# Typed edge scores joined by predicated copy, and two softmax tiles shifted by GpSimd

### Which function is being tuned?

```python
A = (adj != 0)
for i in range(3):                                   # layer 0
    m = einsum('bnd,de->bne', h, weight[i])
    h = gru(einsum('bst,bsd->btd', A, m), h)
x = layernorm(x + h)
...
logits = leaky_relu(s_src[:, :, None, :] + s_dst[:, None, :, :], 0.2)      # layer 1, 4 heads
probs = softmax(where(adj[..., None] == 1, logits, NEG_INF), axis=2)
x = layernorm(x + einsum('bijh,bjhc->bihc', probs, f))
...
e0, e1, e2, e3 = (leaky_relu(einsum('bid,bjd->bij', x * a, x), 0.2) for a in (a0, a1, a2, a3))   # layer 2
alpha = where(adj == 1, e0, NEG_INF)
alpha = where(adj == 2, e1, alpha)
alpha = where(adj == 3, e2, alpha)
alpha = where(adj == 4, e3, alpha)
x = layernorm(x + matmul(softmax(alpha, -1), x))
...
att = softmax(where(adj > 0, leaky_relu(f_i[:, :, None] + f_j[:, None, :], 0.2), NEG), 2)         # layer 3
x = layernorm(x + einsum('bij,bjo->bio', att, h))
```

### What does the change do?

The scores of edge types 2 to 4 no longer get a mask matmul. VectorE makes an int16 tile per type in place of the bf16 mask, and joins the scores by `copy_predicated` under it in place of the maximum. For softmax tiles 0 and 1, GpSimd subtracts the row maxima from the scores in SBUF before the transpose, and the four matmuls with the negative maxima are left out. The lists of all four engines are new, with ages up to 6 where they went to 4. Four semaphores (`masks_ready`, `edge_ready`, `sub_ready` and those of the first norm) count over all slots, and the tile `x13` becomes `x1` and `x3`, where GpSimd's bias and residual now go as well.

```diff
-ON_PE = (0, 1, 2, 3, 4, 5)
+ON_POOL = (0, 1)
...
 POOL_ORDER = [
-    (3, "scale_x", 3), (2, "bias", 0), (2, "residual", 0), (2, "deviation", 1), (3, "deviation", 2),
-    (2, "scale_x", 1), (2, "scale_x", 2), (4, "deviation", 3), (0, "deviation", 0),
+    (3, "deviation", 2), (2, "scale_x", 1), (2, "scale_x", 2), (4, "deviation", 3), (0, "deviation", 0),
+    (2, "scale_x", 3), (0, "bias", 0), (1, "residual", 0), (0, "subtract", 0), (1, "deviation", 1),
+    (0, "subtract", 1),
 ]
 ACT_ORDER = [
...
+    (4, "exponential", 4), (2, "scale", 1), (6, "normalise", 3), (5, "exponential", 5), (2, "exponential", 0),
+    (2, "scale", 2), (3, "normalise", 1),
 ]
 PE_ORDER = [
...
+    (6, "mix", 2), (3, "transpose_p", 1), (3, "scores", 3), (4, "transpose", 1), (3, "transpose_p", 2),
+    (4, "edge_scores", 0), (4, "edge_scores", 1), (5, "transpose", 2), (4, "edge_scores", 2), (5, "values", 1),
...
+    (4, "mix", 1), (5, "transpose_p", 5), (2, "transpose_p", 0), (2, "scores", 2),
 ]
-OLDEST = 4
+OLDEST = 6
...
-        mask = sb("mask", [P, NZ, K + 1, W], BF16)
+        mask = sb("mask", [P, NZ, 2, W], BF16)
+        of_type = sb("of_type", [P, NZ, K - 1, W], I16)
...
                 elif name == "masks":
...
-                    for k in range(K):
-                        V.tensor_scalar(mask[:, Z, k, :], typ_in[:, Z, :], float(k + 1), 1.0, ALU.is_equal, ALU.subtract)
-                    V.tensor_scalar(mask[:, Z, K, :], typ_in[:, Z, :], 0.0, 1.0, ALU.is_gt,
-                                    ALU.subtract).then_inc(masks_ready[Z], 1)
+                    for k in range(1, K):
+                        V.tensor_scalar(of_type[:, Z, k - 1, :], typ_in[:, Z, :], float(k + 1), None, ALU.is_equal)
+                    V.tensor_scalar(mask[:, Z, 0, :], typ_in[:, Z, :], 1.0, 1.0, ALU.is_equal, ALU.subtract)
+                    V.tensor_scalar(mask[:, Z, 1, :], typ_in[:, Z, :], 0.0, 1.0, ALU.is_gt,
+                                    ALU.subtract).then_inc(masks_ready, 1)
...
-                    V.tensor_tensor(score[:, Z, UE % H, :], b1 if n % 2 else b0, score[:, Z, UE % H, :],
-                                    ALU.max).then_inc(e_joined[Z], 1)
+                    V.copy_predicated(score[:, Z, UE % H, :], of_type[:, Z, n - 1, :],
+                                      b1 if n % 2 else b0).then_inc(e_joined[Z], 1)
...
                 elif name == "transpose_p":
-                    if n not in ON_PE:
-                        pe.wait_ge(sub_ready[Z], at(it, U - len(ON_PE), subtracted(n) + 1))
+                    if n in ON_POOL:
+                        pe.wait_ge(sub_ready, len(ON_POOL) * sets(it, Z) - len(ON_POOL) + ON_POOL.index(n) + 1)
...
-                    if n in ON_PE:
-                        for g in range(G):
-                            mm(b1[:, cols(g)], score[:, Z, n % H, cols(g)], ident[:, :], start=(g == 0), stop=False,
-                               is_transpose=True)
+                    for g in range(G):
+                        last = mm(b1[:, cols(g)], score[:, Z, n % H, cols(g)], ident[:, :], start=(g == 0),
+                                  stop=(n in ON_POOL and g == G - 1), is_transpose=True)
+                    if n not in ON_POOL:
                         pe.wait_ge(top_ready[Z], at(it, U, n + 1))
                         for g in range(G):
                             last = mm(b1[:, cols(g)], top[:, Z, n, g:g + 1].to_broadcast([P, P]), neg_ident[:, :],
                                       start=False, stop=(g == G - 1))
...
-                    mm(b, big_ident[:, :], mask[:, Z, n, :], start=True, stop=False)
+                    if n == 0:
+                        mm(b, big_ident[:, :], mask[:, Z, 0, :], start=True, stop=False)
                     for g in range(G):
-                        last = mm(b[:, cols(g)], x_t[:, Z, cols(g)], xs_t[:, Z, n, cols(g)], start=False, stop=(g == G - 1))
+                        last = mm(b[:, cols(g)], x_t[:, Z, cols(g)], xs_t[:, Z, n, cols(g)], start=(n > 0),
+                                  stop=(n > 0 or g == G - 1))
```

More of the change, by code:

```diff
@@ L31 @@
 I32 = mybir.dt.int32
+I16 = mybir.dt.int16
 ALU = mybir.AluOpType
@@ L77 @@
[L77 to L81, removed]
+    (3, "exponential", 1), (4, "copy_x", 1), (4, "scale_x", 0), (5, "normalise", 2), (3, "scale", 3),
@@ L82 @@
+    (4, "copy_edge", 0), (5, "copy_x", 2), (3, "exponential", 2), (2, "normalise", 0), (3, "exponential", 3),
+    (5, "copy_values", 1), (5, "copy_s", 1), (2, "copy_x", 0), (5, "high_rows", 1), (4, "leaky", 4),
+    (2, "copy_values", 0), (2, "copy_s", 0), (2, "high_rows", 0), (5, "scale", 5), (2, "scale", 0),
+    (4, "exponential", 4), (2, "scale", 1), (6, "normalise", 3), (5, "exponential", 5), (2, "exponential", 0),
+    (2, "scale", 2), (3, "normalise", 1),
 ]
 DVE_ORDER = [
-    (4, "expand", 1), (3, "join", 3), (2, "inverse", 0), (2, "divide", 0), (3, "maxima", 4), (4, "maxima", 5),
@@ L85 @@
[L85 to L89, removed]
+    (3, "inverse", 0), (3, "divide", 0), (5, "maxima", 5), (2, "maxima", 0), (3, "statistics", 1),
@@ new lines @@
+    (3, "moments", 1), (4, "inverse", 1), (2, "maxima", 1), (4, "divide", 1), (3, "shift", 1),
+    (4, "statistics", 2), (4, "moments", 2), (5, "inverse", 2), (2, "maxima", 2), (5, "divide", 2),
+    (4, "shift", 2), (5, "statistics", 3), (5, "moments", 3), (0, "statistics", 0), (2, "maxima", 3),
+    (3, "join", 1), (1, "shift", 0), (1, "masks", 0), (3, "join", 2), (3, "join", 3), (4, "low_rows", 1),
+    (0, "moments", 0), (4, "expand", 1), (1, "low_rows", 0), (5, "shift", 3), (3, "maxima", 4),
@@ L90 @@
+    (1, "expand", 0),
 ]
 PE_ORDER = [
[L92 to L96, removed]
@@ L97 @@
-    (1, "mix_heads", 3), (0, "transpose", 0), (3, "scores", 5),
+    (6, "mix", 2), (3, "transpose_p", 1), (3, "scores", 3), (4, "transpose", 1), (3, "transpose_p", 2),
+    (4, "edge_scores", 0), (4, "edge_scores", 1), (5, "transpose", 2), (4, "edge_scores", 2), (5, "values", 1),
+    (3, "transpose_p", 3), (4, "edge_scores", 3), (2, "transpose", 0), (3, "mix_heads", 0),
+    (5, "transpose_s", 1), (2, "values", 0), (3, "mix_heads", 1), (2, "transpose_s", 0), (3, "mix_heads", 2),
+    (3, "mix_heads", 3), (5, "scores", 5), (2, "scores", 0), (4, "transpose_p", 4), (2, "scores", 1),
@@ L150, in program @@
         one_w_t = sb("one_w_t", [P, VW[1]])
[L151 to L154, removed]
         b_ih_c = sb("b_ih_c", [P, 3])
@@ L228, in program @@
             nzn = sb_1("nzn", [P, 2, W])
-        x13 = sb("x13", [P, NZ, W])
+            hw_lo = sb_1("hw_lo", [P, 3 * P], F32R)
+            hw_hi = sb_1("hw_hi", [P, 3 * P], F32R)
+            cw_lo = sb_1("cw_lo", [P, L, 3 * P], F32R)
+            cw_hi = sb_1("cw_hi", [P, L, 3 * P], F32R)
+        x1 = sb("x1", [P, NZ, W])
+        x3 = sb("x3", [P, NZ, W])
         x2 = sb("x2", [P, NZ, G, P + 1])
@@ L289, in program @@
         typ_loaded = sems_z("typ_loaded")
-        masks_ready = sems_z("masks_ready")
+        masks_ready = sem("masks_ready")
+        first_stats = sem("first_stats")
+        first_moments = sem("first_moments")
+        first_added = sem("first_added")
+        first_rstd = sem("first_rstd")
+        first_shift = sem("first_shift")
+        first_normed = sem("first_normed")
         ln_dve = sems_z("ln_dve")
@@ L302, in program @@
         e_joined = sems_z("e_joined")
-        edge_ready = sems_z("edge_ready")
+        edge_ready = sem("edge_ready")
         t_ready = sems_z("t_ready")
         top_ready = sems_z("top_ready")
-        sub_ready = sems_z("sub_ready")
+        sub_ready = sem("sub_ready")
         p_ready = sems_z("p_ready")
@@ L348, in part_1_turns, with sets @@
                         step(name, slot % 2, slot // 2, (turn - age) // (2 * L))
+        def sets(it, Z):
+            return it * NZ + Z + 1
         def later(it):
             return not isinstance(it, int) or it > 0
-        def subtracted(n):
-            return sum(1 for k in range(n) if k not in ON_PE)
         def products(Z, n):
@@ L401, in store_group @@
             def store_group(it, Z):
-                sp.wait_ge(x_normed[Z], at(it, 4, 4))
+                sp.wait_ge(x_normed[Z], at(it, 3, 3))
                 sp.dma_start(out[bass.ds(it * (NZ * G) + Z * G, G), :, :].rearrange("b n d -> n b d"),
@@ L411, in _ @@
                 for Z in ZS:
-                    sp.wait_ge(masks_ready[Z], it)
+                    sp.wait_ge(masks_ready, sets(it - 1, Z))
                     load_types(it, Z)
@@ L448, in step @@
                 if name == "deviation":
-                    pool.wait_ge(ln_dve[Z], at(it, 12, 3 * n + 2))
-                    nc.gpsimd.tensor_tensor(ve[:, Z, n, :], mv[:, Z, n, :, 1], eps[:, :], ALU.add).then_inc(ln_pool[Z], 1)
-                    pool.wait_ge(ln_pool[Z], at(it, 8, 2 * n + 1))
+                    if n == 0:
+                        pool.wait_ge(first_moments, sets(it, Z))
+                    else:
+                        pool.wait_ge(ln_dve[Z], at(it, 9, 3 * n - 1))
```

(75 more changed lines are left out.)

6 lines of the change are left out of this document (3 added, 3 removed).

### Where does the old version spend its time?

One profiled execution on the slowest core, in us unless ns is written; L12 is line 12 of the kernel. 1 busy time (PEld: TensorE's weight loads), 2 busy tenths in 40 slices (PEclk: granted clock), 3 DMA queues, 4 the chain that ended last, 5 costly groups with the idle time before them and its releaser, 6 DMA issues.

```text
span 756.8 us, 12171 instructions
## 1 busy us (share of the span) xinstructions
PE 681.2 (90%) x4314; PEld 574.4 (76%) x4361; DVE 560.9 (74%) x1591; ACT 499.2 (66%) x1035; POOL 228.8 (30%) x264
## 2 busy tenths in 40 slices
PE   5999999999999999457989999999999999999753
PEld 3777777777778787236888888988889888898652
DVE  5588888887978897724568787787777877777642
ACT  3576777776777676333567768777677777777542
POOL 0122222222222222102343354533444344444410
PEclk9999999999999999756899999999999999999985
DMA  5303030303030210000000000020000200000000
GB/s 122 84 0 84 1 84 1 84 1 84 1 83 24 61 56 1 0 14 15 3 14 15 15 15 16 2 71 16 15 15 1 71 15 15 16 7 9 16 14 28
DMA packets 45581, 22.48 MB, mean 30 GB/s; under 512 B 3153, under 2 KB 45521, under 8 KB 45521
## 3 DMA queue, kind: packets, MB, share of 16 engines
q1 hardware_dynamic: 44304, 21.70, 10.4%
q10 hardware_dynamic: 1216, 0.00, 0.1%
HBM read 17.51 MB, written 4.19 MB: 29 GB/s over the span
## 4 chain that ended last, share of the span: by engine, by line
PE 77%; DVE 11%; ACT 6%; issue 4%; DMA 0%; POOL 0%; SPq 0%; POOLq 0%; ACTq 0%; DVEq 0%
PE bank_a L817 6%; PE bank_b L817 5%; PE bank_a L819 4%; PE bank_a L818 4%; PE bank_b L819 4%; PE bank_b L818 4%; PE bank_b L957 3%; PE bank_a L957 3%; PE bank_a L916 3%; DVE mask L730 3%; PE bank_b L916 3%; PE bank_a L887 3%; DVE score L752 3%; PE bank_b L920 3%; PE bank_b L887 3%
## 5 line engine op out<-in xcount | busy, mean ns | idle before, releaser
L759 DVE TENSOR_REDUCE top<-score 128x4 fp32r<-128x512 f32 x96 | 65.1, 680 | 37.2 <-ACT score L577 36.5
L440 POOL TENSOR_TENSOR zh<-z_g,h_t 128x512 f32<-128x512 f32 x32 | 41.3, 1290 | 149.7 <-ACT z_g L523 149.7
L450 POOL TENSOR_TENSOR ve<-mv,eps 128x4 f32<-128x4 f32 x64 | 12.9, 202 | 191.8 <-DVE mv L718 191.8
L452 POOL TENSOR_TENSOR rstd<-ve,minus_half 128x4 f32<-128x4 f32 x64 | 64.7, 1011 | 5.0
L546 ACT ACTIVATE x<-y,nmr,rstd 128x128 f32<-128x128 f32 x128 | 52.8, 483 | 11.0 <-DVE nmr L722 11.0
L511 ACT CAST h_hi<-h_t 128x512 fp32r<-128x512 f32 x32 | 19.8, 620 | 50.1 <-DVE h_t L681 50.1
L456 POOL TENSOR_TENSOR prob_t<-x_t,edge_a_c 128x512 f32<-128x512 f32 x48 | 49.3, 1042 | 9.0 <-ACT x_t L551 9.0
L440 POOL TENSOR_TENSOR zh<-z_g,x_t 128x512 f32<-128x512 f32 x16 | 20.6, 1287 | 98.5 <-ACT z_g L523 98.5
L711 DVE BATCH_NORM_STATS2 stats<-y 128x6 f32<-128x128 f32 x192 | 41.6, 279 | 2.9 <-POOL y L471 2.8
L471 POOL TENSOR_TENSOR y<-x_t,y 128x512 f32<-128x512 f32 x16 | 20.4, 1275 | 68.5 <-DVE x_t L768 68.5
L684 DVE TENSOR_TENSOR h_lo<-h_t,h_hi 128x512 fp32r<-128x512 f32 x32 | 22.2, 693 | 21.9 <-ACT h_hi L511 21.9
(11 more groups left out here) (231 smaller groups left out, 2267.0 us busy)
## 6 DMA issues: line engine op xcount, KB each, us to landing
x_in<-in_x SPq DMA_DIRECT2D x8, 512.0 KB, 4.2
typ_in<-in_adj SPq DMA_DIRECT2D x8, 512.0 KB, 5.5
y_all<-in_x SPq DMA_DIRECT2D x8, 512.0 KB, 6.6
typ_in<-in_adj SPq DMA_DIRECT2D x16, 256.0 KB, 3.6
out_x<-score SPq DMA_DIRECT2D x16, 256.0 KB, 2.3
w_raw<-in_L_gnn_w_ih SPq DMA_DIRECT2D x1, 192.0 KB, 3.1
w_raw<-in_L_gnn_weight SPq DMA_DIRECT2D x1, 192.0 KB, 3.3
w_raw<-in_L_gnn_w_hh SPq DMA_DIRECT2D x1, 192.0 KB, 3.3
```

What stands on the lines that cost most here:

```text
L440: nc.gpsimd.tensor_tensor(zh[:, X, :], z_g[:, X, :], old[:, X, :], ALU.mult).then_inc(zh_ready[X], 1)
L452: nc.gpsimd.tensor_tensor(rstd[:, Z, n, :], ve[:, Z, n, :], minus_half[:, :], ALU.pow).then_inc(ln_pool[Z], 1)
L759: V.tensor_reduce(top[:, Z, n, :], g4(score[:, Z, n % H, :]), AX.X, ALU.max).then_inc(top_ready[Z], 1)
```

### How fast was the old version?

| | before |
|---|---|
| time, median of 3 runs (lowest to highest) | 758.54 us (756.25 to 758.54) |
| the profiled execution, its own time and its span | 758.57 us, 756.8 us |
| TensorE busy (PE) | 681.2 us, 90%, 4314 instructions |
| VectorE busy (DVE) | 560.9 us, 74%, 1591 instructions |
| ScalarE busy (ACT) | 499.2 us, 66%, 1035 instructions |
| GpSimd busy (POOL) | 228.8 us, 30%, 264 instructions |
| chain that ended last | PE 77%, DVE 11%, ACT 6%, issue 4% |
| store of a result, issue to landing | 2.3 us, x16 |

### What was expected?

TensorE was taken to bound the second part: 26 us less matmul work, about 13 of 16 groups at 1.62 us giving 21 us, about 20 us off 758.5 after waits, so 739 us, range 724 to 751.

### Did it help?

Run time went up by 0.82%.

| | before | after |
|---|---|---|
| time, median of 10 runs (lowest to highest) | 757.46 us (754.95 to 758.65) | 763.74 us (759.08 to 766.63) |
| ratio of the times | | 1.0082, 95% interval 1.0056 to 1.0107 |
| profiled execution: time, span | 758.57 us, 756.8 us | 763.76 us, 762.0 us |
| TensorE busy, instructions | 681.2 us, 4314 | 674.0 us, 4154 |
| VectorE busy | 560.9 us | 567.4 us |

What follows compares the result with a forecast made beforehand.

Steps and rivals of the forecast that it cites:

- TensorE sets the pace, being busy 95.82 of 100 us.: Second part, 500 to 600 us: TensorE is the limit; VectorE is busy 78.80, ScalarE 75.54, GpSimd 42.79; no engine replaces it.
- The price of a matmul is the distance between starts: 1.62 us per group, 26 us in all.: TensorE, 16 groups: removing two maxima sets at 0.48 us and three mask matmuls at 0.22 us saves 26 us.
- Two GpSimd passes fit in its idle half, and the predicated copy takes as long as the maximum.: Per group: two added GpSimd passes of 1.27 us each fit; VectorE's predicated copy equals the max join, a fifth spare.
- The wait for the store may cost some microsecond in part of the groups.: ScalarE's head 2 scaling waits for the fourth result's store, 2.3 us from issue to landing; some microsecond may be lost.
- the sum: Whole kernel: about 13 of 16 groups at 1.62 us give 21 us; about 20 us faster than 758.5 was forecast.
- the far end: Strongest way to the other side: VectorE and waits pace the beat, giving 765 us; chance of slower 0.07.
- three things that must come together to reach 765 us: Predicated copy twice as long from PSUM, store wait stalling every group 1 to 2 us, deeper order lengthening both ends.
- The ends give little.: Ends of the second part: bound by waits, TensorE busy 32.27 of the last 57 us, so fewer matmuls give little.

### Why was the prediction wrong?

The main cause of the slowdown is a store put on the chain that sets the beat. In the new lists ScalarE normalises the fourth result into the buffer of head 2's scores and scales head 2 of the next group in the same slot only two exponentials later, so it waits for the store, which takes 2.3 us, once for each group that reuses a slot: 17.5 us in 12 times, and 1.36 us of the beat each, 16 us in all. With the result written elsewhere, so that this wait is gone, and nothing else changed, the changed kernel took 749.1 us in place of 763.7, and its beat (the time in which every engine goes through its list once) at full clock 22.98 us in place of 24.34; the beat of the kernel before is 23.48 us. The one wait turns a gain of 0.5 us per beat into a loss of 0.86 us. A smaller cost than these 16 us are three beats of the changed kernel's profile in which TensorE's granted clock fell to half, 1.4 us longer each, some 4 us in all; the profile of before has none among its twelve steady beats. What brings them on stays open.

**TensorE sets the pace, being busy 95.82 of 100 us.** This is the step that failed first. The beat of the kernel before was a closed chain with 5.2 us on TensorE and 18.3 us over ScalarE, VectorE and GpSimd; during the latter TensorE had other work, which made it look full, but it ended in a wait of 0.8 us for the copy of x. With only the join changed and every list kept, three matmuls per group went and the beat was 23.53 us against 23.48, the time 761.1 us against 757.4, most of which three beats with the clock at half make up in its profile. TensorE came 0.3 us earlier to the middle of the beat, and a small VectorE instruction there took 0.3 us longer, as it ended in both kernels with the GpSimd pass beside it. The idle times in the timelines of one beat would have told, as each names what ended it; the chain's shares of the whole span (77% on TensorE) hid it. The Trainium skill ("Perfetto Trace Analysis", "Identifying the Most-Contended Engine") calls the matmul busy share a poor measure of how near TensorE is to its peak, since its instructions are pipelined. This trace agrees that they are (four matmuls that show 0.64 us start 0.48 us before the next), and here the 95.82 us were no proof of a limit either.

**The price of a matmul is the distance between starts: 1.62 us per group, 26 us in all.** The prices held nearly. Putting the eight maxima matmuls per group back on TensorE in the changed kernel raised its busy time by 0.9 us per beat, where 0.96 was reckoned; with the join alone the starts around each removed mask matmul moved together by 0.18 to 0.22 us, where 0.22 was. What failed was to take them off the whole time: with the eight matmuls back the beat stayed at 24.33 us, and the time was 766.5 us, 2.8 us more. Work taken from a place where TensorE waits anyway was worth nothing.

**Two GpSimd passes fit in its idle half, and the predicated copy takes as long as the maximum.** Both held as sizes: a subtraction took 1.04 us (1.27 was taken), a predicated copy 0.73 us against 0.69. The idle share hid an order, though: in the new list the two scalings of x (2.04 us) and two deviations (2.4 us) stand one behind the other in the chain between the copy of x and the first norm. With just the deviation of the first norm put ahead of the scalings, where GpSimd stood idle, the kernel took 752.1 us and its beat 23.6 us, 0.7 us less.

**The wait for the store may cost some microsecond in part of the groups.** The place was named rightly, the size was not: the sum took about 1 us off for it. It came for all twelve groups that reuse a slot and cost 1.36 us each, 16 us in all. A stall of this size had been put at the far end, as one of three things that must come together to reach 765 us, with a predicated copy twice as long (it was not) and longer ends (together they were 6.7 us shorter). That the measured time lies near 765 does not bear that sum out.

**The ends give little.** The filling of the pipeline became 9.6 us shorter and the end 2.9 us longer. The shorter filling came with the new lists and not with the join, with which alone it took 72.4 us against 72.5; with the maxima back on TensorE it took 65.5 us against 62.9. What in the lists did it wasn't isolated.

With the store's wait gone and the deviation earlier the same work took 735.4 us, beat 22.28 us. That is close to the 739 us that were forecast, but for a kernel other than this one, and in part by luck: the forecast had 1.62 us from each beat and little from the ends, while of the 21.7 us between the two profiles 13.1 came from the twelve steady beats and 11.2 from the filling. The forecast priced the work and not the order.

### What carries over to other kernels?

In a software pipeline with fixed lists per engine, find the chain that closes on itself in one beat, and price a change by what it adds to or takes off that chain; a busy share of 96% doesn't say that the engine is the limit. When lists are rearranged, look for each DMA whose landing is waited for and count how much work stands between its issue and that wait: less than its time from issue to landing (2.3 us here) and it becomes part of the beat. A wait on that chain costs nearly its full length every beat (1.36 of 1.46 us here), and taking out two such pieces adds up, until another way through the beat becomes the longer one: moving 1.2 us of deviation gave 0.7.

### What did the runs show of the hardware?

- TensorE's granted clock can fall to half (1.2 in place of 2.4 GHz) in a kernel that keeps it 94% busy. With the join alone three drops of some 3 us each came between 400 and 700 us, each costing 1.6 us; the kernel before, 96% busy, shows none in its profile, and the changed kernel without the store wait, 95% busy in its beats at full clock, shows six, 1.3 us each. That activity is what gives the full clock is what the Trainium skill states ("TensorE: Matmul & The Clock Gate", "What's actually happening"); with the join alone the drops came at TensorE's wait of about 1 us for the copy of x, but nine of twelve beats had that wait and no drop, and what picks the beat stays open.
- A VectorE instruction of 128x4 elements took 1.0 us where it met a GpSimd pass, against 0.16 us at its median. In the changed kernel this instruction, the shift of the first norm, started at 507.69 and the GpSimd scaling at 507.63, and both ended at 508.67 to 508.68:

```profile
507.63 1.04 POOL L474 TENSOR_TENSOR prob_t<-x_t,edge_a_c 128x512 f32<-128x512 f32 x1
```

```profile
507.69 0.99 DVE L748 SCALAR_TENSOR_TENSOR nmr<-mv,rstd 128x4 f32<-128x4 f32 x1 [0.51 <-POOL rstd L470]
```

  The Trainium skill ("SBUF — State Buffer", "Summary: rules for kernel authors") says that a VectorE instruction with two inputs in SBUF and a GpSimd instruction that reads SBUF block each other, the later one waiting until the first is done. The two equal ends agree with it, and so do those of the kernel before (515.08 and 515.06) and with the join alone (515.90 and 515.88); no run here took the GpSimd pass away by itself. The shift stood on the chain, so 0.8 us of the changed kernel's beat may be due to it, and 0.5 us of the beat before.
- `copy_predicated` with an int16 mask in SBUF and 128x512 float32 from PSUM took 0.73 us, the maximum of the same shapes 0.69 us, and a mask costs VectorE the same 0.41 us as int16 and as bf16.
